# Attention's output within down projection 3, the second norm's transposes ahead of up projection 6, the first best-of search behind the logits, the router's product later

### What does this kernel compute?

```python
xn = layernorm(x)
# time mixing
h = ln(xn); hx = shift(h)
k, v, sr = (mix of h, hx) @ kw, @ vw, sigmoid(@ rw)
rwkv = sr * wkv(decay, first, k, v)          # a scan over time
x1 = xn + rwkv @ ow
# channel mixing
h2 = ln(x1); kk = relu(mix(h2) @ f_kw)**2
att = x1 + sigmoid(mix(h2) @ f_rw) * (kk @ f_vw)
# experts
top2 of softmax(xn @ Wr), shares normalized
moe = sum_e share_e * (gelu(xn @ W1[e] + b1[e]) @ W2[e] + b2[e])
return x + att + moe
```

### What was edited?

On TensorE, the router's product goes from before the transposes of `z_tok` to behind the first chunk of up projection 1; `attention_out` goes from behind down projection 3 to behind its first tile; `turn_h2` goes from behind up projection 6 to ahead of it. On ScalarE, `gelu(6)` goes behind the two activations that make `h2`. On VectorE, the halo's statistics go ahead of the split of the router's weights; the first best-of search goes to directly behind the logits; the subtraction for `b2_parts` goes behind `npp`; `hm`'s first column goes behind `xkp`; and around the second norm, `split_w1(6)`, `split_w1(7)`, `take_y(3)`, `take_y(4)` and the splits of `fk`, `w6` and `fv` change places.

```diff
--- before.py
+++ after.py
@@ -284,6 +284,10 @@
             pe.wait_ge(x_split, 2)
             for m in first:
                 mm(H[m][:], w1_hi[:, 0, m * P:(m + 1) * P], x_lo[:], start=False, stop=True).then_inc(up_done, 1)
+            pe.wait_ge(norm_zm, 1)
+            turn(A[1], z_tok, range(NT)).then_inc(zmT_ps, 1)
+            up(0, range(3, HC))
+            up(1, range(0, 1))
             pe.wait_ge(wr_split, 1)
             for n in range(NT):
                 cols = slice(n * P, (n + 1) * P)
@@ -291,10 +295,6 @@
                 last = mm(Y[1][:, 2 * n * EXP:(2 * n + 1) * EXP], x_lo[:, cols], wr_parts[:, 0:EXP],
                           start=False, stop=True)
             last.then_inc(logit_ps, 1)
-            pe.wait_ge(norm_zm, 1)
-            turn(A[1], z_tok, range(NT)).then_inc(zmT_ps, 1)
-            up(0, range(3, HC))
-            up(1, range(0, 1))
             pe.wait_ge(norm_zp, 1)
             turn(A[2], zp_tok, range(NT)).then_inc(zpT_ps, 1)
             up(1, range(1, HC))
@@ -400,11 +400,12 @@
             down(2)
             up(4)
             up(5)
-            down(3)
+            down(3, (0,))
             attention_out()
+            down(3, (1, 2, 3))
             down(4)
+            turn_h2()
             up(6)
-            turn_h2()
             up(7)
             down(5)
             gate_in()
@@ -506,10 +507,10 @@
             act.wait_ge(w2_in[6], 16)
             A_(w6_hi, w_sb[:, 6, 1, :], ACT.Copy).then_inc(w6_rounded, 1)
             A_(fv_hi, mats_sb[:, FV_W:FV_W + HID], ACT.Copy).then_inc(fv_rounded, 1)
-            gelu(6)
             act.wait_ge(h2T_ps, 1)
             A_(h2_halo[:], A[2][:, P - 1:P], ACT.Identity, bias=vec(LN2_B), scale=vec(LN2_W))
             A_(h2[:, 1:], A[1][:], ACT.Identity, bias=vec(LN2_B), scale=vec(LN2_W)).then_inc(h2_ready, 1)
+            gelu(6)
             gelu(7, range(0, 1))
             for m in range(HC):
                 A_(g6_hi[:, m], g[:, 6 % G_BUFS, m, :], ACT.Copy).then_inc(g6_rounded, 1)
@@ -623,15 +624,15 @@
                 dve.wait_ge(x_rounded, i + 1)
                 V.tensor_tensor(x_lo[:, cols], (A[0], Y[0])[i][:, 0:2 * P], x_hi[:, cols].bitcast(f32), ALU.subtract)\
                  .then_inc(x_split, 1)
+            dve.wait_ge(x_pre_in, 16)
+            moments(xp_tok, bnp, mvp, NT)
+            step(V.tensor_scalar(column(varp[:, 0:NT]), mvp[:, :, 1:2], 1.0 + EPS, EPS * EPS, ALU.mult, ALU.add))
+            V.tensor_scalar(varp[:, NT:], mvp[:, NT - 1, 1:2], EPS, None, ALU.add).then_inc(pre_stats, 1)
             dve.wait_ge(small_in, 16)
             V.tensor_copy(wr_parts[:, 0:EXP], small_sb[:, WR:WR + EXP]).then_inc(wr_rounded, 1)
             dve.wait_ge(wr_rounded, 1)
             V.tensor_tensor(wr_parts[:, EXP:], small_sb[:, WR:WR + EXP], wr_parts[:, 0:EXP].bitcast(f32), ALU.subtract)\
              .then_inc(wr_split, 1)
-            dve.wait_ge(x_pre_in, 16)
-            moments(xp_tok, bnp, mvp, NT)
-            step(V.tensor_scalar(column(varp[:, 0:NT]), mvp[:, :, 1:2], 1.0 + EPS, EPS * EPS, ALU.mult, ALU.add))
-            V.tensor_scalar(varp[:, NT:], mvp[:, NT - 1, 1:2], EPS, None, ALU.add).then_inc(pre_stats, 1)
             split_w1(1)
             dve.wait_ge(rstd_pre, 1)
             for n in range(NT):
@@ -643,16 +644,15 @@
             parts = Y[1][:, 0:2 * NT * EXP].rearrange("p (n o) -> p n o", o=2 * EXP)
             after(step(V.tensor_copy(lg2[:], parts[:, :, EXP:])))
             V.tensor_tensor(lg[:], parts[:, :, 0:EXP], lg2[:], ALU.add).then_inc(logit_sb, 1)
-
-            rest = slice(NT * EXP, 2 * NT * EXP)
-            dve.wait_ge(b2_rounded, 1)
-            V.tensor_tensor(b2_parts[rest], b2_sb[rest], b2_parts[rest].bitcast(f32), ALU.subtract).then_inc(b2_split, 1)
+            dve.wait_ge(logit_sb, 1)
+            dve.wait_ge(const_ready, 8)
+            first_best(lg, m1, eq, tie, f1, pick1)
 
             dve.wait_ge(hp_ready, 1)
             dve.wait_ge(zero_ready, 1)
-            first = step(V.tensor_scalar(hm[:, 0:1], hp[:, TOK:], vec(CARRY), None, ALU.mult))
             after(step(V.tensor_tensor(difp[:], hp[:, 1:], hp[:, 0:TOK], ALU.subtract)))
             mix(xkp[:], difp[:], hp[:, 0:TOK], TMK).then_inc(xkp_ready, 1)
+            first = step(V.tensor_scalar(hm[:, 0:1], hp[:, TOK:], vec(CARRY), None, ALU.mult))
             dve.wait_ge(hm_ready, 1)
             after(first)
             own_dif = step(V.tensor_tensor(dif[:], hm[:, 1:], hm[:, 0:TOK], ALU.subtract))
@@ -665,6 +665,10 @@
                                    pp[:, 0:1]).then_inc(pre_max, 1)
             dve.wait_ge(pre_max, 1)
             V.tensor_scalar(npp[:], pp[:, 0:1], -1.0, None, ALU.mult).then_inc(npp_ready, 1)
+
+            rest = slice(NT * EXP, 2 * NT * EXP)
+            dve.wait_ge(b2_rounded, 1)
+            V.tensor_tensor(b2_parts[rest], b2_sb[rest], b2_parts[rest].bitcast(f32), ALU.subtract).then_inc(b2_split, 1)
             dve.wait_ge(kx_ready, 2)
             dve.wait_ge(negw_ready, 1)
             pp_scan = step(V.tensor_tensor_scan(pp[:, 1:], negw[:, 0:1].to_broadcast([P, TOK]), kx[:, 0:TOK], pp[:, 0:1],
@@ -679,9 +683,6 @@
             V.tensor_tensor(ex_o[:, 0, :], pp[:], pm[:], ALU.subtract).then_inc(args_o, 1)
             V.scalar_tensor_tensor(out=ex_o[:, 1, :], in0=kx[:], scalar=vec(FIRST), in1=pm[:],
                                    op0=ALU.add, op1=ALU.subtract).then_inc(args_o, 1)
-            dve.wait_ge(logit_sb, 1)
-            dve.wait_ge(const_ready, 8)
-            first_best(lg, m1, eq, tie, f1, pick1)
             after(step(V.scalar_tensor_tensor(out=lg2[:], in0=pick1[:], scalar=MASKED, in1=lg[:],
                                               op0=ALU.mult, op1=ALU.add)))
             first_best(lg2, m2, eq2, tie2, f2, pick2)
@@ -743,9 +744,6 @@
             dve.wait_ge(y_taken, NT * 3)
             dve.wait_ge(b2_ps, 1)
             V.tensor_tensor(flat(acc[:]), flat(acc[:]), A[1][:], ALU.add).then_inc(acc_ready, 1)
-            split_w1(6)
-            split_w1(7)
-            take_y(3)
             dve.wait_ge(o_ps, 1)
             after(halo_xn)
             V.tensor_tensor(x1_tok[:, NT, :], A[2][:, 0:P], xn_tok[:, NT, :], ALU.add).then_inc(x1_ready, 1)
@@ -753,20 +751,18 @@
             dve.wait_ge(x1_ready, 2)
             moments(x1_tok, bn2, mv2, NT + 1)
             V.tensor_scalar(column(var2[:]), mv2[:, :, 1:2], EPS, None, ALU.add).then_inc(stats2, 1)
-            dve.wait_ge(fk_rounded, 1)
-            V.tensor_tensor(fk_lo[:], mats_sb[:, FK_W:], fk_hi[:].bitcast(f32), ALU.subtract).then_inc(fk_split, 1)
-            dve.wait_ge(w6_rounded, 1)
-            V.tensor_tensor(w6_lo, w_sb[:, 6, 1, :], w6_hi.bitcast(f32), ALU.subtract).then_inc(w6_split, 1)
+            split_w1(6)
+            split_w1(7)
             dve.wait_ge(rstd2, 1)
             for n in range(NT + 1):
                 last = V.tensor_scalar(z2_tok[:, n, :], x1_tok[:, n, :], mv2[:, n, 0:1], r2[:, n:n + 1],
                                        ALU.subtract, ALU.mult)
             last.then_inc(norm2, 1)
-            take_y(4)
-            dve.wait_ge(y_taken, NT * 5)
-            after(step(V.tensor_tensor(flat(acc[:]), flat(acc[:]), flat(x1_tok[:, 0:NT, :]), ALU.add)))
-            dve.wait_ge(fv_rounded, 1)
-            V.tensor_tensor(fv_lo, mats_sb[:, FV_W:FV_W + HID], fv_hi.bitcast(f32), ALU.subtract).then_inc(fv_split, 1)
+            take_y(3)
+            dve.wait_ge(fk_rounded, 1)
+            V.tensor_tensor(fk_lo[:], mats_sb[:, FK_W:], fk_hi[:].bitcast(f32), ALU.subtract).then_inc(fk_split, 1)
+            dve.wait_ge(w6_rounded, 1)
+            V.tensor_tensor(w6_lo, w_sb[:, 6, 1, :], w6_hi.bitcast(f32), ALU.subtract).then_inc(w6_split, 1)
             dve.wait_ge(h2_ready, 1)
             after(step(V.tensor_scalar(h2[:, 0:1], h2_halo[:], vec(CARRY), None, ALU.mult)))
             after(step(V.tensor_tensor(dif2[:], h2[:, 1:], h2[:, 0:TOK], ALU.subtract)))
@@ -776,6 +772,11 @@
             V.tensor_copy(xk2_hi[:], xk2[:]).then_inc(xk2_rounded, 1)
             dve.wait_ge(xk2_rounded, 1)
             V.tensor_tensor(xk2_lo[:], xk2[:], xk2_hi[:].bitcast(f32), ALU.subtract).then_inc(xk2_ready, 1)
+            take_y(4)
+            dve.wait_ge(y_taken, NT * 5)
+            after(step(V.tensor_tensor(flat(acc[:]), flat(acc[:]), flat(x1_tok[:, 0:NT, :]), ALU.add)))
+            dve.wait_ge(fv_rounded, 1)
+            V.tensor_tensor(fv_lo, mats_sb[:, FV_W:FV_W + HID], fv_hi.bitcast(f32), ALU.subtract).then_inc(fv_split, 1)
 
             def split_g6(m):
                 dve.wait_ge(g6_rounded, m + 1)
```

### What does the profiler show before the change?

One profiled execution on the slowest core, in us unless ns is written; L12 is line 12 of the kernel. 1 busy time (PEld: TensorE's weight loads), 2 busy tenths in 40 slices (PEclk: granted clock), 3 DMA queues, 4 the chain that ended last, 5 costly groups with the idle time before them and its releaser, 6 DMA issues.

```text
span 78.7 us, 1256 instructions; the slowest of 8 cores (78.4 to 78.7 us)
## 1 busy us (share of the span) xinstructions
PE 73.1 (93%) x424; PEld 58.0 (74%) x424; DVE 66.5 (84%) x173; ACT 49.8 (63%) x86; POOL 7.6 (10%) x26
## 2 busy tenths in 40 slices
PE   2989998999999999999999999998799999999970
PEld 1314896655989965799887999984689878886960
DVE  3099947996999899999999999997999949995780
ACT  1459983995974998993299980019599369560000
POOL 6220073000000070000000000034000000000000
DMA  0999999999900000000000000000001110000003
GB/s 4 226 195 298 305 308 299 349 284 347 316 27 0 0 0 0 8 0 0 0 12 0 0 0 0 0 0 0 0 23 27 35 43 14 0 4 0 0 0 133
DMA packets 4150, 6.41 MB, mean 81 GB/s; under 512 B 560, under 2 KB 1744, under 8 KB 4144
## 3 DMA queue, kind: packets, MB, share of 16 engines
q1 hardware_dynamic: 3856, 6.18, 26.6%
q10 hardware_dynamic: 288, 0.16, 0.9%
HBM read 6.06 MB, written 0.28 MB: 80 GB/s over the span
## 4 chain that ended last, share of the span: by engine, by line
issue 33%; DVE 29%; PE 22%; DMA 4%; POOL 4%; ACT 3%; POOLq 2%; DVEq 0%; ACTq 0%
PE ps_y L255 7%; DMA x_tok<-x_own 4%; DVE shared L787 3%; PE ps_h L255 2%; POOLq L39 2%; POOL rp L859 2%; POOL ed L864 2%; PE ps_a L231 2%; DVE pp L670 2%; DVE xn_tok L611 2%; DVE g_lo L782 2%; DVE z_tok L762 1%; DVE zp_tok L638 1%; PE ps_a L304 1%; PE ps_h L225 1%
## 5 line engine op out<-in xcount | busy, mean ns | idle before, releaser
L439 ACT ACTIVATE g<-ps_h,small_sb 128x512 f32<-128x512 f32 x32 | 21.3, 691 | 9.5 <-PE ps_h L227 9.1
L255 PEld LDWEIGHTS ps_y<-w_sb,g 128*128 128x128 f32 x200 | 23.4, 192 | 1.3 <-issue 1.0
L255 PE MATMUL ps_y<-w_sb,g 128*128 128x128 f32 x200 | 23.6, 275 | 0.0
L225 PE MATMUL ps_h<-x_hi,w_hi 128*128 128x512 f32 x29 | 12.3, 423 | 0.1
L227 PE MATMUL ps_h<-x_hi,w_lo 128*128 128x512 f32 x29 | 11.5, 395 | 0.0
L226 PE MATMUL ps_h<-x_lo,w_hi 128*128 128x512 f32 x29 | 11.4, 394 | 0.0
L261 PE MATMUL ps_h<-warm 128*128 128x512 bf16 x13 | 5.5, 562 | 1.7 <-DVE warm L590 1.5
L225 PEld LDWEIGHTS ps_h<-x_hi,w_hi 128*128 128x128 f32 x29 | 5.5, 188 | 1.8 <-ACT g L439 0.5
L227 PEld LDWEIGHTS ps_h<-x_hi,w_lo 128*128 128x128 f32 x29 | 5.4, 188 | 1.3
L226 PEld LDWEIGHTS ps_h<-x_lo,w_hi 128*128 128x128 f32 x29 | 5.5, 189 | 0.9
L587 DVE SCALAR_TENSOR_TENSOR acc<-ps_y,w_thrice,acc 128x128 f32<-128x128 f32 x20 | 5.6, 343 | 0.1
(11 more groups left out here) (215 smaller groups left out, 133.9 us busy)
## 6 DMA issues: line engine op xcount, KB each, us to landing
w_sb<-w SPq DMA_DIRECT2D x16, 256.0 KB, 8.1
mats_sb<-mats SPq DMA_DIRECT2D x1, 640.0 KB, 10.1
xp_tok<-x_pre SPq DMA_DIRECT2D x1, 256.0 KB, 5.3
shared<-w_rows SPq DMA_DIRECT2D x1, 256.0 KB, 9.8
b_sb<-b SPq DMA_DIRECT2D x1, 192.0 KB, 5.9
kvr_sb<-kvr SPq DMA_DIRECT2D x1, 192.0 KB, 6.0
out<-out_sb SPq DMA_DIRECT2D x1, 192.0 KB, 1.9
x_tok<-x_own ACTq DMA_DIRECT2D x1, 128.0 KB, 3.3
```

The source lines that it names most:

```text
L225: mm(dst, w_h, a_h, start=True, stop=False)
L255: last = mm(dst, g[:, e % G_BUFS, m, n * P:(n + 1) * P], w_sb[:, e, 1, m * P:(m + 1) * P], start=(m == 0), stop=(m == HC - 1))
L439: A_(g[:, e % G_BUFS, m, :], H[i % 3][:], ACT.Gelu, bias=vec(B1 + i)).then_inc(gelu_done, 1)
```

### How fast was the old version?

| | before |
|---|---|
| median of 3 runs | 80.68 us (80.61 to 80.69) |
| the profiled execution's own time | 80.52 us |
| its span on the slowest core | 78.7 us (78.4 to 78.7 over the cores) |
| granted TensorE clock, all cores | 1.0 |
| TensorE busy | 73.1 us (93%) |
| VectorE busy | 66.5 us (84%) |
| ScalarE busy | 49.8 us (63%) |
| GpSimd busy | 7.6 us (10%) |

### Faster or slower?

New time over old: 1.1009, so slower.

| | before | after |
|---|---|---|
| median of the first measurement, 6 runs each | 80.67 us (80.48 to 80.92) | 88.61 us (88.50 to 88.97) |
| ratio to before | | 1.1009 (1.0969 to 1.1049) |
| span of the slowest core in the profiled execution | 78.7 us | 86.7 us |
| spans of the six cores whose clock held | 78.4 to 78.7 us (all eight) | 78.9 to 79.6 us |
| measured again beside before, 10 executions | 80.86 us | 81.32 us, ratio 1.0046 (1.0009 to 1.0083) |

A forecast was written before the change was run, and what follows sets the result against it. TensorE was taken to set the time from 31 to 63 us, so waits there count. -0.5 + 1.7 - 0.8 = +0.4 us turned 80.68 into 81.1 us, range 80.3 to 81.6, slower by over 0.2% at 0.61.

The forecast's parts named there:

- 80.68 becomes 81.1 us: Whole kernel: last step, adding the summed changes in TensorE's waits, +0.4 us, to the time before.
- the ways to the other side: Strongest one: VectorE keeps the whole 1.1 us, rw ready near 44.9, stall 0.9 us, time 80.3 us; faster given 0.27.
- TensorE reaches down projection 3 0.5 us earlier: TensorE loses the 0.38 us wait before up projection 3 and, with the router's product moved, a little more: 0.5 us.
- VectorE keeps only 0.35 us of the 1.1 us it saves: VectorE's early rows: 1.1 us less, but wT's subtraction waits for ScalarE's copy, so rw comes only 0.35 us earlier.
- A new wait of 1.7 us for `rw` ahead of the attention's output: TensorE: down projection 3's first tile ends at 43.97, the output waits for rw at 45.68; stall 1.7 us.
- The wait of 0.8 us for the second norm goes: Second norm's transposes: sums start about 2 us earlier, down projections 3 and 4 cover them, the 0.78 us z_tok wait goes.
- ScalarE's `h2` ahead of gelu 6 does not hold up the up projections: Around the second norm: ScalarE's h2 ahead of gelu 6 was thought not to hold up projection 7; no size given.
- The sum, +0.4 us: Whole kernel: -0.5 us on TensorE's front, +1.7 us stall for rw, -0.8 us second norm wait, together +0.4 us.

### Why was the prediction right on the waits and wrong on the time?

**The measured outcome.** The kernel was first measured at 88.61 us where 81.1 was forecast (80.3 to 81.6). The main cause is the granted TensorE clock: on the cores that set the time it fell from 1.0 to 0.81 at 13 us and stayed there. In the profiled execution those cores took 86.7 us, others, running the same code at 1.0, 78.9 to 79.6 us: the fall costs about 7 to 8 us. The rows bear the price out: an up projection's passes start 0.26 us apart on a fallen core and 0.23 us on another.

**Why the clock fell is open.** The same code measured twice more, on two chips, kept its clock in 18 of 18 executions and took 81.32 and 81.21 us; which chip the first measurement ran on is not on record. The front part of the change by itself (the router's product and the halo's statistics moved, nothing else), which does the same work up to 13 us, kept its clock in 18 executions; the changed kernel with the front part undone lost it in one of ten; the changed kernel with six more matrix passes ahead of the router's product kept it in two. So no part of the code could be tied to the fall. Against mere chance speaks that it came in all eight executions of the changed kernel first measured, while the kernel before kept 1.0 in its profile and its usual time beside it, and kept its clock in 53 later executions. Nearly all fallen cores of the first measurement read a mean of 0.84, like the profiled two, so by an estimate from the means they too fell near 13 us; in the kernel with the front part undone two cores read 0.82 and two 0.93, which would be a fall ahead of 13 us and one far behind it, if each fell once and stayed down. Whether another kernel would have fallen in the first measurement could not be tried, since the fall did not come back in the later ones of the changed kernel.

The Trainium skill, page "TensorE: Matmul & The Clock Gate", Part 1, describes a peak-current limit that takes a whole die to 13/16 of the clock (81.2%) once three of its cores run dense matrix products. The level agrees with the 0.81 here; the rest does not, and the measurement decides: cores 2 and 3 fell alone while cores 0 and 1 of their die kept 0.998 and 0.996, and the kernel before, with TensorE of all eight cores busy about 93% of the span, kept 1.0. That this limit is what made the clock fall is not shown.

**The step that failed** is the last one of the sum, "80.68 becomes 81.1 us". It added waits read at a clock of 1.0 to a time measured at 1.0 and took for granted that the changed kernel would be granted the same clock. No fall of the clock stood in the range or among the ways to the other side. What the runs showed in its place is a clock of 0.81 from 13 us on in the first measurement, worth 7 to 8 us, and +0.2 to +0.5 us where the clock held.

**The terms of the sum**, judged at a clock of 1.0:

- *TensorE reaches down projection 3 0.5 us earlier.* It measured 0.42 us, from 43.54 to 43.12 us.
- *VectorE keeps only 0.35 us of the 1.1 us it saves, because the subtraction for `wT` waits for ScalarE's copy.* `rw` came 0.41 us earlier. The loss is where it was put, on ScalarE's queue, but is taken one step earlier: VectorE waits 0.50 us, from 29.55 to 30.05 us, for the rounding of expert 3's weights. In the kernel before, the subtraction did not wait for the copy, which had ended 0.25 us ahead of it; in the changed kernel the copy came 0.20 us earlier, as reckoned, and the subtraction began 0.04 us behind its end.
- *A new wait of 1.7 us for `rw` ahead of the attention's output.* It measured 1.50 us.
- *The wait of 0.8 us for the second norm goes.* It went. But the reason given, that the norm's sums start earlier and the rest of the down projections cover the norm, was not needed, so this term came right in part by luck: with the order on TensorE and ScalarE put back, and VectorE's new order kept, the normalized tiles were ready at 53.27 us and asked for at 53.88. VectorE's new order, which takes the norm's sums as soon as the attention's output is there instead of behind two weight splits and expert 3's result, brings the tiles from 55.50 to 53.27 us together with what the earlier parts gain.
- *ScalarE's `h2` ahead of gelu 6 does not hold up the up projections.* On a core that kept its clock TensorE waited for nothing there.
- *The sum, +0.4 us.* The two later measurements gave +0.46 us and +0.23 us, the latter not clear of zero. The three terms as measured (0.42 us gained, 1.50 us lost, 0.78 us gained) add up to +0.30 us; the forecast gain and the forecast stall were both a little too large, and these two errors partly cancel.

**What the change costs and gains at 1.0.** With the attention's output and the second norm's transposes put back on TensorE, and gelu 6 on ScalarE, the kernel took 80.13 us, 1.19 us less than the whole change on the same chip and 0.73 us less than before. So the rest of the change pays, and these three moves together lose more than that. That it is the attention's output is read from the traces: it asks for `rw` 1.5 us before it is there, with three tiles of ready work behind it in the queue, and this is the only time that TensorE idles from 43 to 55 us (10.50 of 12 us busy, against 12.00 with the moves put back). The three were not undone one by one. Less than 1.5 us comes back, as TensorE then waits 0.69 us for VectorE near the end, at 70 us. Of the rest, the front part alone gained nothing (80.83 us beside 80.91, 80.80 beside 80.98), so the gain hangs on VectorE's new order, by itself or together with the front part; its pieces were not measured apart.

### What carries over to other kernels?

Work moved ahead in an in-order queue is worth nothing before its operand is there: compare the time at which the operand is ready with the new time at which it is asked for, and count the ready work that stands behind it. Shortening a producer's queue moves its end only as far as its next wait for a third engine (here 0.41 us of 1.1), so follow the chain past the saving before it is counted. Look at the granted clock of every core before explaining a time: the cores of one execution that kept their clock are the comparison for those that did not, and one measurement at a fallen clock says little about the code until it is repeated.

### What did the runs show of the hardware?

- In the first measurement of the changed kernel the granted clock fell in a single pair of cores (2 and 3) in one execution, in three of the pairs 0 and 1, 2 and 3, 4 and 5, 6 and 7 in others, and in all four in two; the members of a pair fell together in nearly all of them. In the profiled execution it fell to 0.81 at 13 us and stayed down to the end (a mean of 0.84).
- A clock of 0.81 from 13 us on made the span 10% longer (86.7 against 79.0 us): passes of 512 columns went from 0.23 to 0.26 us, and the waits that the faster cores have behind 13 us, 1.5 us for `rw` above all, are not in the trace of core 2.
- Identical code gave 88.6 us in one measurement and 81.2 to 81.3 us in two others, with the kernel before at 80.7 to 81.0 us in all three.
